# An FFN–attention–FFN kernel: first expert layers ahead of the second, weights asked for in another order, 62 more small products at the head

## The chip, the cores and the metric

The kernel runs on the 8 NeuronCores of one Trainium2 chip, one batch element (512 tokens of 256 values) on each, and the cores exchange nothing. The time is the device time in microseconds of the slowest core. Below, PE is TensorE (PEld its weight loads), DVE is VectorE, ACT is ScalarE, POOL is GpSimd and SP is the engine that issues most DMAs.

## The reference

```python
x = L0_attn_x                                   # (8, 512, 256) float32
x = x + 0.5 * ffn(layernorm(x))                 # f = 0, "the first part"
x = x + attention(layernorm(x))                 # 4 branches, 16 heads
x = x + 0.5 * ffn(layernorm(x))                 # f = 1, same weights
# ffn: in each group of 32 tokens every one of 128 experts chooses one token
logits = einsum('bntd,des->bntes', grouped, Wc) + bc + tie
perm = (logits == max(logits, axis=tokens))
permuted = einsum('bntd,bntes->bnesd', grouped, perm)
inner = relu(einsum('bnesd,esdf->bnesf', permuted, W1) + b1)      # 256 -> 32
result = einsum('bnesf,esdf->bnesd', inner, W2) + b2              # 32 -> 256
out = einsum('bnesd,bntes->bntd', result, perm)
```

## The kernel before, in words

Every engine has its program written out by hand; semaphores join them, and the order of the lines is the order of the work.

**Head of PE** (L712 to L717): 60 products of 16 columns (`FILL`, L64 and L714), then 9 of 512 columns (`keep_warm`, L492) on a zeroed tile, which compute nothing; then `ffn(0)`. There `turn_xn` (L501) transposes the normalized tokens, L508 and L512 make the logits, L520 turns the choice, `gather` (L529) picks the tokens of the experts in two halves of 32 products, and ACT and DVE copy them to SBUF (L245, L361).

**Head of DVE**: statistics of both halves of x (L329, L332), and only then the normalization of the first half (L341), so the first transpose on PE waits for the landing of the second half of x.

**Expert layers.** The 128 experts are taken in four quarters g. `first_layer(g)` (L545 to L557) is 32 float32 products, 64 records in the profile; DVE adds the bias (`hidden`, L366), PE turns the result (`turn_hidden`, L564), ACT applies relu (L250), `second_layer(g)` (L567 to L578) is 16 products, 32 records, into two PSUM banks; DVE turns each bank (`turn_blocks`, two of L373). Banks are used in pairs, so `second_layer(g)` for g of 2 and 3 waits for the `turn_blocks` of g-2. `tokens_own(t)` (L581, L582) starts the sums of the output rows, `expert_rows` (L378) and `to_tokens` (L588) finish them. PE's order before is that of L592 to L609, given in the diff; DVE's is L381 to L388.

**DMA.** SP issues the first half of x, waits for `first` (identity and Wc), then issues W1 in four quarters of 1 MB (b1 behind the first), W2 in four of 1 MB, then the four parts of Wqkv, each behind the second layer of a quarter (`s_yp`), then Wo. ACT issues `first`, the second half of x and the small tensors (L209 to L212). The output is issued by SP at the very end.

**PE's instructions** are themselves brought by DMA while the kernel runs (queue q8 of the profile).

Of the kernel before, what the change touches and what calls it, by code (L numbers as in the profile page):

```python
# [40 lines left out]
NQR = NOCT // OQ  # L41
# [19 lines left out]
WARM = {"stage": (9, 4, 10), "xn": (0, 5, 5), "xT": 2, "end": 2, "tokens": ((2, 2, 5), (2, 2, 2)), "choice": (2, 2), "chosen": 2}  # L61


FILL = 60  # L64

FIRST = {"idf": P, "wc": C * NX}
REST = {"b2": D, "qmask": 2, "kmask": 2, "kshift": 2,
# [3 lines left out]
def macaron(nc, ins, out):  # L71
# [66 lines left out]
    s_first, s_rest, s_x, s_out = sem("first"), sem("rest"), [sem(f"x{h}") for h in range(HALVES)], sem("out")  # L138
# [22 lines left out]
    with block:  # L161
        @block.sync
        def _(sp):

            sp.dma_start(x[:, 0:TH], ins["x"][0:HT].rearrange("(t p) d -> p t d", p=P)).then_inc(s_x[0], 16)
            sp.wait_ge(s_first, 16)
            for g in range(NQR):
                sp.dma_start(w1[:, g * OQ:(g + 1) * OQ], ins["w1"][:, g * OQ:(g + 1) * OQ], max_dma_last_dim=PIECE).then_inc(s_w1[g], 16)
                if g == 0:
                    sp.dma_start(b1[:], ins["b1"], max_dma_last_dim=PIECE).then_inc(s_b1, 16)  # L170
            for g in range(NQR):
                sp.dma_start(w2[:, g * QD:(g + 1) * QD], ins["w2"][:, g * QD:(g + 1) * QD], max_dma_last_dim=PIECE).then_inc(s_w2[g], 16)
            for i in range(DIL):
                sp.wait_ge(s_yp, i + 1)
                sp.dma_start(wqkv[:, i], ins["wqkv"][:, i], max_dma_last_dim=PIECE).then_inc(s_wqkv[i], 16)
            sp.dma_start(wo[:], ins["wo"], max_dma_last_dim=PIECE).then_inc(s_wo, 16)

            for t in range(NT):
                sp.dma_start(bo[t * RB:t * RB + DIL], ins["bo"]).then_inc(s_bo, 16)

            for t in range(NT):
                sp.wait_ge((s_x_act, s_x_dve)[t % 2], (2 * NT, 0)[t % 2] + t // 2 + 1)
                sp.dma_start(out[t * P:(t + 1) * P], x[:, t]).then_inc(s_out, 16)
            sp.wait_ge(s_out, 16 * NT)
# [20 lines left out]
        SET_ALL = 11  # L205
# [109 lines left out]
        def _(dve):  # L315
# [28 lines left out]
            def ffn(f):  # L344

                for h in range(HALVES):
                    n, groups = HALVES * f + h + 1, slice(h * NG // HALVES, (h + 1) * NG // HALVES)
                    logits = PS[:, LG[h], 0:HT].rearrange("p (n t) -> p n t", t=GT)
                    dve.wait_ge(s_logit, n)
                    dve.tensor_reduce(mx[:, groups], logits, AX.X, ALU.max).then_inc(s_mx, 1)  # L350
                    dve.wait_ge(s_mx, n)
                    dve.tensor_tensor(choiceT[:, h * HT:(h + 1) * HT].rearrange("p (n t) -> p n t", t=GT), logits,
                                      mx[:, groups, None].broadcast_to([P, NG // HALVES, GT]), ALU.is_equal
                                      ).then_inc(s_choiceT, 1)
                dve.wait_ge(s_choice_turned, HALVES * f + 2)
                dve.tensor_copy(choice[:, TH:NT].rearrange("p t (x o) -> p t x o", x=X2), PS[:, CH[1], 0:HT].rearrange("p (t o x) -> p t x o", t=TH, x=X2)
                                ).then_inc(s_choice[1], 1)
                for h in range(HALVES):
                    dve.wait_ge(s_gat, HALVES * f + h + 1)
                    for g in range(ACT_GROUPS[h], G):  # L360
                        dve.tensor_copy(by_group[:, h, :, g], PS[:, h * G + g].rearrange("p (t c x o) -> p t c x o", t=TH, c=C, x=X2)  # L361
                                        ).then_inc(s_PT_dve, 1)

                def hidden(g):
                    dve.wait_ge(s_h, NQR * f + g + 1)
                    dve.tensor_tensor(hs[:, g], PS[:, HID[g % 2], 0:OQ * XF], b1[:, g], ALU.add).then_inc(s_hs, 1)  # L366

                by_octet = blocks.rearrange("p n d (g q o x) -> p g o q d x n", g=NQR, q=QD, o=2)

                def turn_blocks(g):  # L370
                    dve.wait_ge(s_yp, NQR * f + g + 1)
                    for o in range(2):
                        dve.transpose(by_octet[:, g, o], PS[:, 2 * (g % 2) + o].rearrange("p (q d s) -> p q d s", q=QD, d=DB)  # L373
                                      ).then_inc(s_blocks, 1)

                def expert_rows(t):
                    dve.wait_ge(s_blocks, 2 * NQR * (f + 1))
                    dve.transpose(z[:, t * G:(t + 1) * G], blocks[:, t * G:(t + 1) * G]).then_inc(s_z, 1)  # L378

                dve.wait_ge(s_b1, 16)  # L380
                hidden(0)  # L381
                hidden(1)
                hidden(2)
                turn_blocks(0)
                hidden(3)
                turn_blocks(1)
                turn_blocks(2)
                turn_blocks(3)  # L388
                for t in range(NT - 1):
                    expert_rows(t)  # L390
                if f == 0:
                    statistics(1, 0)
                expert_rows(NT - 1)
                if f == 0:
                    normalize(1, 0)
                    statistics(1, 1)
                    normalize(1, 1)
                else:
                    for t in range(1, NT, 2):
                        dve.wait_ge(s_sum, NT * f + t + 1)  # L400
                        dve.tensor_copy(x[:, t], PS[:, TOKB[t], 0:D]).then_inc(s_x_dve, 1)
# [85 lines left out]
        def _(pe):  # L487
# [16 lines left out]
            def ffn(f):  # L504
# [40 lines left out]
                def first_layer(g):  # L545
                    pe.wait_ge(s_w1[g], 16)
                    if g >= 2:
                        pe.wait_ge(s_hs, NQR * f + g - 1)
                    for m in range(OQ):
                        at = m * XF  # L550
                        for c in range(C):
                            for k in range(K):
                                xs = k * NOCT + g * OQ + m
                                op = pe.matmul(PS[k * 32:(k + 1) * 32, HID[g % 2], at:at + XF],  # L554
                                               PT[:, c, :, :, xs].rearrange("p x n -> p (x n)"),
                                               w1[:, g * OQ + m, c, k], start=c == 0, stop=c == C - 1)
                    op.then_inc(s_h, 1)  # L557

                def turn_hidden(g):
                    pe.wait_ge(s_hs, NQR * f + g + 1)  # L560
                    if g >= 2:
                        pe.wait_ge(s_hT, NQR * f + g - 1)
                    for q in range(QD):
                        op = pe.transpose(PS[:, HTP[g % 2], q * P:(q + 1) * P], hs[:, g, q * P:(q + 1) * P], idf)  # L564
                    op.then_inc(s_ht, 1)

                def second_layer(g):  # L567
                    pe.wait_ge(s_hT, NQR * f + g + 1)
                    pe.wait_ge(s_w2[g], 16)
                    if g >= 2:  # L570
                        pe.wait_ge(s_blocks, 2 * (NQR * f + g - 1))
                    for q in range(QD):
                        for k in range(K):
                            for o in range(2):
                                op = pe.matmul(PS[k * 32:(k + 1) * 32, 2 * (g % 2) + o, q * D:(q + 1) * D],  # L575
                                               hT[o * XF:(o + 1) * XF, g, q, k * 32:(k + 1) * 32],
                                               w2[o * XF:(o + 1) * XF, g * QD + q, k], start=True, stop=True)
                    op.then_inc(s_yp, 1)  # L578

                def tokens_own(t):  # L580
                    pe.matmul(PS[:, TOKB[t], 0:D], choiceT[:, t * P:(t + 1) * P], b2h[:], start=True, stop=False)  # L581
                    pe.matmul(PS[:, TOKB[t], 0:D], idf, x[:, t], start=False, stop=False)  # L582
# [10 lines left out]
                first_layer(1)  # L593
                turn_hidden(0)
                first_layer(2)
                second_layer(0)
                turn_hidden(1)
                first_layer(3)
                second_layer(1)
                turn_hidden(2)  # L600
                if f == 0:
                    pe.wait_ge(s_set, 11)
                second_layer(2)
                turn_hidden(3)
                tokens_own(0)
                second_layer(3)
                tokens_own(1)
                tokens_own(2)
                tokens_own(3)  # L609
                for t in range(NT):  # L610
                    to_tokens(t)
                    if t < NT - 1:
# [207 lines left out]
```

## Time and profile before

| | us |
|---|---|
| three runs | 139.24, 139.63, 142.71 |
| median | 139.63 |
| the profiled execution | 139.51 |
| its span on the slowest core (7) | 137.5 |
| spans of the eight cores | 131.3 to 137.5 |
| busy on core 7: PE, PEld, DVE, ACT | 118.3, 79.6, 75.7, 34.0 |

The span runs from the first to the last instruction of a core; 139.51 less 137.5 leaves 2.0 us around it. Times in the rows are microseconds from the start of the span. "xN" counts records, and a float32 product with data in both operands has two. "PEclk" is the granted TensorE clock, in tenths of full speed (5 is 1.2 GHz, 9 or more is 2.4 GHz). "issue" is time in which the engine waited for nothing that the profile shows.

### The profile page before, as it was taken

How to read it: one execution, taken by the hardware profiler on the slowest of the kernel's cores; microseconds unless marked ns; L12 is line 12 of the kernel's file. 1: busy time of each engine (PE TensorE's matmuls, PEld its weight loads, DVE VectorE, ACT ScalarE, POOL GpSimd, SP SyncE). 2: the span in 40 equal slices, each digit the busy share in tenths (PEclk: the TensorE clock that was granted, in tenths of full speed). 3: DMA queues.
4: the chain of work that ended last, by engine and by line, in shares of the span. 5: the costliest groups of instructions: out<-in, count | busy, mean ns of one | idle time of the engine just before them, and what ended most of it. 6: DMA issues, size and time to landing. Idle time of an engine off the chain costs nothing.

```text
span 137.5 us, 3826 instructions; the slowest of 8 cores (131.3 to 137.5 us)
## 1 busy us (share of the span) xinstructions
PE 118.3 (86%) x1732; PEld 79.6 (58%) x1732; DVE 75.7 (55%) x152; ACT 34.0 (25%) x72; POOL 4.7 (3%) x16
## 2 busy tenths in 40 slices
PE   6949987539289989999999999999899987999891
PEld 5226655426035624699789888877445665655620
DVE  0270424116055798249959688376345434289992
ACT  1321053101011023710110536631553153111020
POOL 7050000000000000000000000000000000000000
PEclk9995599995955999999999999999999999999998
DMA  3899999999939886000000000000000000000013
GB/s 106 200 242 322 322 353 332 330 319 281 303 89 244 179 268 264 0 2 0 5 0 0 0 5 0 5 5 0 2 0 0 0 5 5 5 0 5 0 38 114
DMA packets 8083, 14.95 MB, mean 109 GB/s; under 512 B 370, under 2 KB 1540, under 8 KB 8068
## 3 DMA queue, kind: packets, MB, share of 16 engines
q1 hardware_dynamic: 7504, 13.92, 33.5%
q10 hardware_dynamic: 564, 0.80, 2.2%
q8 instruction: 13, 0.21, 0.6%
q14 instruction: 2, 0.02, 0.0%
HBM read 14.20 MB, written 0.52 MB: 107 GB/s over the span
## 4 chain that ended last, share of the span: by engine, by line
PE 72%; DVE 12%; issue 7%; DMA 4%; ACT 3%; ACTq 1%
PE PS L575 8%; PE PS L554 7%; PE PS L643 6%; PE PS L667 6%; PE PS L621 6%; PE PS L492 5%; DVE back L378 4%; PE PS L512 4%; DMA x<-in_x 4%; PE PS L529 3%; PE PS L684 3%; DVE pool_b L373 3%; PE PS L693 3%; PE PS L630 3%; PE PS L564 3%
## 5 line engine op out<-in xcount | busy, mean ns | idle before, releaser
L373 DVE STREAM_TRANSPOSE pool_b<-PS 128x512 f32<-128x512 f32 x16 | 15.7, 1053 | 9.6 <-PE PS L575 9.6
L492 PE MATMUL PS<-idle 128*128 128x512 bf16 x64 | 19.4, 424 | 0.0
L554 PE MATMUL PS<-w,pool_a 128*32 128x64 f32 x512 | 10.5, 236 | 5.8 <-issue 4.0
L575 PE MATMUL PS<-w,hT 64*32 64x256 f32 x256 | 11.5, 443 | 3.7 <-issue 3.2
L554 PEld LDWEIGHTS PS<-w,pool_a 128*32 128x32 f32 x512 | 9.3, 146 | 7.8 <-issue 5.1
L419 DVE TENSOR_REDUCE mw<-PS 128x4 f32<-128x512 f32 x16 | 10.2, 684 | 3.1 <-PE PS L643 2.9
L272 ACT ACTIVATE pool_a<-PS 128x512 f32<-128x512 f32 x16 | 8.6, 596 | 9.5 <-PE PS L667 8.7
L492 PEld LDWEIGHTS PS<-idle 128*128 128x128 bf16 x64 | 5.8, 106 | 8.6 <-issue 5.8
L250 ACT ACTIVATE hT<-PS 128x256 f32<-128x256 f32 x8 | 3.1, 386 | 28.8 <-PE PS L564 28.8
L366 DVE TENSOR_TENSOR back<-PS,b 128x256 f32<-128x256 f32 x8 | 3.4, 420 | 11.0 <-PE PS L554 11.0
L378 DVE STREAM_TRANSPOSE back<-pool_b 128x1024 f32<-128x1024 f32 x8 | 9.3, 1214 | 0.1
L575 PEld LDWEIGHTS PS<-w,hT 64*32 64x32 f32 x256 | 4.5, 118 | 7.8 <-issue 5.8
L643 PE MATMUL PS<-pool_b 32*128 32x128 f32 x128 | 8.6, 282 | 0.0
L667 PE MATMUL PS<-pool_b 32*128 32x128 f32 x128 | 8.5, 283 | 0.1
L621 PE MATMUL PS<-xT,wqkv 128*128 128x128 f32 x64 | 8.1, 280 | 0.3 <-ACT xT L227 0.3
L643 PEld LDWEIGHTS PS<-pool_b 32*128 32x128 f32 x128 | 7.4, 186 | 1.3 <-issue 0.7
L621 PEld LDWEIGHTS PS<-xT,wqkv 128*128 128x128 f32 x64 | 7.5, 192 | 1.0 <-ACT xT L227 0.8
L667 PEld LDWEIGHTS PS<-pool_b 32*128 32x128 f32 x128 | 7.4, 186 | 1.0 <-issue 0.9
L329 DVE BATCH_NORM_STATS2 st<-x 128x6 f32<-128x256 f32 x10 | 3.8, 411 | 6.3 <-DMA x<-in_x 6.3
L350 DVE TENSOR_REDUCE mx<-PS 128x8 f32<-128x256 f32 x4 | 1.7, 424 | 8.7 <-PE PS L512 8.7
L588 PE MATMUL PS<-back,choiceT 128*32 128x256 f32 x64 | 5.1, 391 | 1.4 <-DVE back L378 1.4
L245 ACT ACTIVATE pool_a<-PS 128x512 f32<-128x512 f32 x10 | 5.3, 596 | 3.5 <-PE PS L529 3.5
(77 smaller groups left out, 152.5 us busy)
## 6 DMA issues: line engine op xcount, KB each, us to landing
w<-in_w SPq DMA_DIRECT2D x8, 1024.0 KB, 16.4
wqkv<-in_wqkv SPq DMA_DIRECT2D x4, 768.0 KB, 6.4
wo<-in_wo SPq DMA_DIRECT2D x1, 1024.0 KB, 8.9
b<-in_b SPq DMA_DIRECT2D x1, 512.0 KB, 9.2
out<-x SPq DMA_DIRECT2D x4, 128.0 KB, 1.8
rest<-in_rest ACTq DMA_DIRECT2D x1, 332.5 KB, 6.0
x<-in_x SPq DMA_DIRECT2D x1, 256.0 KB, 4.5
x<-in_x ACTq DMA_DIRECT2D x1, 256.0 KB, 5.4
```

What stands on the lines that cost most here:

```text
L245: act.activation(by_group[:, h, :, g], PS[:, h * G + g].rearrange("p (t c x o) -> p t c x o", t=TH, c=C, x=X2), ACT.Copy).then_inc(s_PT_ac ...
L272: act.activation(prob[:, i % 2, b].rearrange("p s q -> p (s q)"), PS[:, b], ACT.Exp).then_inc(s_exp, 1)
L373: dve.transpose(by_octet[:, g, o], PS[:, 2 * (g % 2) + o].rearrange("p (q d s) -> p q d s", q=QD, d=DB)).then_inc(s_blocks, 1)
L378: dve.transpose(z[:, t * G:(t + 1) * G], blocks[:, t * G:(t + 1) * G]).then_inc(s_z, 1)
L419: dve.tensor_reduce(rows[:, :, :, b * RB], PS[:, b].rearrange("p (c o k) -> p c o k", c=C, o=2), AX.X, ALU.max).then_inc(s_mw[h], 1)
L492: pe.matmul(PS[:, bank], idle[:, 0:P], idle[:], start=True, stop=True)
L512: op = pe.matmul(PS[:, LG[h], 0:HT], wc[:, c], xT[:, c, h * HT:(h + 1) * HT], start=False, stop=c == C - 1)
L554: op = pe.matmul(PS[k * 32:(k + 1) * 32, HID[g % 2], at:at + XF], PT[:, c, :, :, xs].rearrange("p x n -> p (x n)"), w1[:, g * OQ + m, c, k ...
L575: op = pe.matmul(PS[k * 32:(k + 1) * 32, 2 * (g % 2) + o, q * D:(q + 1) * D], hT[o * XF:(o + 1) * XF, g, q, k * 32:(k + 1) * 32], w2[o * X ...
L621: op = pe.matmul(PS[:, QK[i % 2], e * M:(e + 1) * M], wqkv[:, i, c, e * P:(e + 1) * P], xT[:, c, i * M:(i + 1) * M], start=c == 0, stop=c ...
L643: op = pe.matmul(PS[:, b, j * M:(j + 1) * M], qm[b * RB:(b + 1) * RB, i, j // 2, j % 2], km[b * RB:(b + 1) * RB, i, j // 2, j % 2], start= ...
L667: op = pe.matmul(PS[:, b, j * M:(j + 1) * M], km[b * RB:(b + 1) * RB, i, j // 2, j % 2], qm[b * RB:(b + 1) * RB, i, j // 2, j % 2], start= ...
```

## The change

SP does not wait for `first` any more and issues W1 right behind the first half of x; Wqkv and Wo come behind one wait for the third quarter of W2 and not behind the second layers. The head has 122 small products instead of 60. In the first FFN, PE does the first layer of all four quarters and all four turns before the second layer of any, and the `tokens_own` of t = 0 and 2 ahead of the second layer of quarter 2, those of 1 and 3 ahead of that of quarter 3. DVE does its fourth `hidden` before its first `turn_blocks`. The second FFN keeps its order.

```diff
-FILL = 60
+FILL = 122
@@ sync
             sp.dma_start(x[:, 0:TH], ...).then_inc(s_x[0], 16)
-            sp.wait_ge(s_first, 16)
             for g in range(NQR):
                 sp.dma_start(w1[...quarter g...]).then_inc(s_w1[g], 16)
...
+            sp.wait_ge(s_w2[2], 16)
             for i in range(DIL):
-                sp.wait_ge(s_yp, i + 1)
                 sp.dma_start(wqkv[:, i], ...).then_inc(s_wqkv[i], 16)
             sp.dma_start(wo[:], ...).then_inc(s_wo, 16)
@@ vector, ffn
                 hidden(2)
+                if f == 0:
+                    hidden(3)
                 turn_blocks(0)
-                hidden(3)
+                if f == 1:
+                    hidden(3)
                 turn_blocks(1)
@@ tensor, ffn
                 first_layer(2)
-                second_layer(0)
-                turn_hidden(1)
-                first_layer(3)
-                second_layer(1)
-                turn_hidden(2)
                 if f == 0:
-                    pe.wait_ge(s_set, 11)
-                second_layer(2)
-                turn_hidden(3)
-                tokens_own(0)
-                second_layer(3)
-                tokens_own(1)
-                tokens_own(2)
-                tokens_own(3)
+                    turn_hidden(1)
+                    first_layer(3)
+                    turn_hidden(2)
+                    turn_hidden(3)
+                    second_layer(0)
+                    second_layer(1)
+                    pe.wait_ge(s_set, SET_ALL)
+                    tokens_own(0)
+                    tokens_own(2)
+                    second_layer(2)
+                    pe.wait_ge(s_hT, NQR)
+                    tokens_own(1)
+                    tokens_own(3)
+                    second_layer(3)
+                else:
...
```

## Rows read from the trace of the kernel before

**Rows 1.** Page of core 7: granted TensorE clock and DMA in 40 slices of 3.4 us.
```profile
PEclk9995599995955999999999999999999999999998
DMA  3899999999939886000000000000000000000013
```
**Rows 2.** Spans and mean granted clock of two cores.
```profile
core 1: 131.3 us, clock 0.974
core 7: 137.5 us, clock 0.935
```
**Rows 3.** Chain that ended last, core 7: start, length, what.
```profile
1.85 5.36 DMA x<-in_x
...
25.99 3.62 issue
...
34.96 2.67 issue
```
**Rows 4.** Timeline, core 7, head: start, length, engine, line, operation, count.
```profile
1.30 1.77 PE L714 MATMUL PS<-idle 128*128 128x16 bf16 x60 [1.30 <-POOL idle L188]
2.92 4.00 PE L492 MATMUL PS<-idle 128*128 128x512 bf16 x9
...
4.39 0.38 SPq L168 DMA_DIRECT2D w<-in_w  x1
...
7.23 0.75 DVE L329 BATCH_NORM_STATS2 st<-x 128x6 f32<-128x256 f32 x2 [1.02 <-DMA x<-in_x]
...
8.85 1.52 PE L501 MATMUL PS<-first,xn 128*128 128x128 f32 x8 [1.93 <-DVE xn L341]
...
19.83 1.17 PE L529 MATMUL PS<-choice,xn 32*128 32x128 f32 x32 [0.52 <-DVE choice L356]
...
22.46 2.16 PE L554 MATMUL PS<-w,pool_a 128*32 128x64 f32 x128 [0.92 <-ACT pool_a L245]
```
**Rows 5.** Timeline, core 1, the same head (two rows), and DVE on core 2.
```profile
7.54 1.52 PE L501 MATMUL PS<-first,xn 128*128 128x128 f32 x8 [1.22 <-DVE xn L341]
...
17.85 2.16 PE L554 MATMUL PS<-w,pool_a 128*32 128x64 f32 x128 [0.92 <-ACT pool_a L245]
...
5.89 0.72 DVE L329 BATCH_NORM_STATS2 st<-x 128x6 f32<-128x256 f32 x2
```
**Rows 6.** Busy time by stretch, core 7: us, PE, PEld, DVE, ACT, POOL, granted clock, DMA share.
```profile
10.30:17.10 6.80, 6.80 (x17) 4.57 (x17) 1.70 (x4) 0.60 (x1) 0.28 (x1) 0.50 1.01 321
...
37.60:44.40 6.80, 6.24 (x62) 2.98 (x69) 3.88 (x4) 0.77 (x2) 0.00 (x0) 0.50 0.61 166
```
**Rows 7.** Timeline, core 7, expert layers of the first FFN.
```profile
24.92 1.07 PE L554 MATMUL PS<-w,pool_a 128*32 128x64 f32 x54
...
29.61 0.45 PE L554 MATMUL PS<-w,pool_a 128*32 128x64 f32 x10 [3.62 <-issue]
...
37.63 1.10 PE L575 MATMUL PS<-w,hT 64*32 64x256 f32 x14 [2.67 <-issue]
...
39.88 1.96 PE L575 MATMUL PS<-w,hT 64*32 64x256 f32 x32 [0.52 <-issue]
```
**Rows 8.** Timelines, core 1 (two rows), core 3 (two), core 1 (one).
```profile
24.89 0.45 PE L554 MATMUL PS<-w,pool_a 128*32 128x64 f32 x10 [3.37 <-issue]
...
33.99 0.66 PE L575 MATMUL PS<-w,hT 64*32 64x256 f32 x14 [0.86 <-issue]
...
30.91 0.64 PE L554 MATMUL PS<-w,pool_a 128*32 128x64 f32 x10 [4.08 <-issue]
...
37.01 0.66 PE L575 MATMUL PS<-w,hT 64*32 64x256 f32 x14 [0.29 <-issue]
...
37.80 1.09 PE L575 MATMUL PS<-w,hT 64*32 64x256 f32 x32
```
**Rows 9.** DMA queue q8, core 7: whole span, 27.0 to 28.2, 35.0 to 36.2 us.
```profile
q8 instruction: 13, 0.21, 0.6%
...
q8 instruction: 1, 0.02, 4.8%
...
q8 instruction: 1, 0.02, 5.4%
```
**Rows 10.** Timelines, last `turn_blocks` of the first FFN on core 7 and core 1.
```profile
45.43 1.94 DVE L373 STREAM_TRANSPOSE pool_b<-PS 128x512 f32<-128x512 f32 x2 [1.56 <-PE PS L575]
...
39.01 1.95 DVE L373 STREAM_TRANSPOSE pool_b<-PS 128x512 f32<-128x512 f32 x2 [0.29 <-PE PS L575]
```

More of the change, by code:

```diff
@@ L595, in ffn @@
                 first_layer(2)
-                second_layer(0)
-                turn_hidden(1)
-                first_layer(3)
-                second_layer(1)
-                turn_hidden(2)
-                if f == 0:
-                    pe.wait_ge(s_set, 11)
-                second_layer(2)
-                turn_hidden(3)
-                tokens_own(0)
-                second_layer(3)
-                tokens_own(1)
-                tokens_own(2)
-                tokens_own(3)
+                if f == 0:
+                    turn_hidden(1)
[13 more added lines that the diff above has]
+                else:
+                    second_layer(0)
+                    turn_hidden(1)
+                    first_layer(3)
+                    second_layer(1)
+                    turn_hidden(2)
+                    second_layer(2)
+                    turn_hidden(3)
+                    tokens_own(0)
+                    second_layer(3)
+                    tokens_own(1)
+                    tokens_own(2)
+                    tokens_own(3)
                 for t in range(NT):
```

## The prediction, made before the changed kernel was run

> **What bounds the kernel now.** I read the spans of the cores first: core 7 sets the time with 137.5 us, core 1 needs 131.3, at a granted clock of 0.935 and 0.974 [rows 2]. So it matters where the slow core loses what the fast one does not. The slices of the page say it: the clock of core 7 falls to its lower level around 10 us and in two stretches up to 44 us, and the DMA engines are full until about 38 us and busy until 55 [rows 1]. Behind that both are alike: from the end of the last turned block of the first FFN, 45.43 + 1.94 = 47.37 on core 7 and 40.96 on core 1 [rows 10], to the end of the span there are 90.1 and 90.3 us. The whole change acts ahead of that point, so I forecast the point and add 90.1, and 2.0 for what lies around the span (139.51 against 137.5; the median of the runs is 139.63, 0.1 more).
>
> Up to the start of the first layer (FL) core 7 needs 22.46 us, core 1 17.85. The first transpose starts at 8.85 and 7.54; from there it is 13.6 against 10.3 us [rows 4, 5]. The 3.3 us are the clock: on core 7 PE idles 1.93 us ahead of the transposes, and 10.3 to 17.1 us is granted at 0.50, 1.2 GHz [rows 4, 6]; core 1 stays at 2.4 GHz.
>
> From FL on, the chain has two holes marked "issue" on core 7, of 3.62 and 2.67 us [rows 3]. They lie at the same instruction on every core: after record 54 of `first_layer(2)` and after record 18 of `second_layer(1)` [rows 7, 8], in the middle of a run of products where nothing is waited for. Between them are 10 + 32 + 2 + 64 + 18 = 126 products and as many weight loads, with a few waits 256 instructions. The instruction queue brings 13 packets of 16 KB (0.21 MB), one at 27.0 to 28.2 and one at 35.0 to 36.2 us, each some 2.4 us ahead of the end of a hole [rows 7, 9]. My reading: PE's program arrives in pieces of 256 instructions, one ahead, and the next is asked for when PE passes into the last one it has. Under the weight stream that takes long. The piece boundary ahead of the first hole is 128 products earlier, record 56 of the first layers, at FL + 0.95; the hole ends at FL + 7.15, so 6.2 us after the boundary on core 7 (7.0 on the slowest to fetch, core 0). From the end of the first hole to that of the second it is 8.0 us on core 7, 9.1 on core 1, 6.1 on core 3 [rows 7, 8].
>
> **Change by part.** *62 small products.* 62 times 1.77/60 us is 1.83 us [rows 4]. The nine large ones then end at 6.92 + 1.83 = 8.75 at the latest. On core 7 that closes nearly the whole hole ahead of 8.85; where the hole was short (core 1, 7.54) PE comes up to 1.2 us late, or less if the last of them run at the higher clock. Value: clock kept, 3.3 us back on core 7; bounds 0 and 3.3, and a loss up to 1.2 on cores that were fast.
>
> *W1 at once.* SP issued it at 4.39 [rows 4]; now it stands at about 1.2, so 3.2 us earlier. The weights land perhaps 2 us earlier. That is worth nothing while the program pieces, not the weights, end the waits. The price is on the second half of x, which is issued at 1.85 on the other queue and then shares the engines. It landed at 7.21 on core 7 and by 5.89 on core 2 [rows 3, 5]. Bounds 5.9 and 7.2 + 3.8, the upper from the time an instruction packet stood under the weight stream (boundary at 23.4 us, packet at 27.2 [rows 9]). I take 7.7, near the cores where it was late. The first transpose follows 8.85 - 7.23 = 1.6 us later: 9.3. FL = 9.3 + 10.3 + 0.3 (transposes still at the low clock) = 19.9, against 22.46.
>
> Here a page bears on it. By the Trainium skill, "DMA: Bandwidth & Descriptors", Queues, rings and completion order, each DMA engine takes turns between its queues packet by packet. By that the half of x would be stretched and not held up, and the time would be the 137.6 below; by the instruction packet, 3.8 us behind its boundary, it could stand behind a backlog, and the time would be that of rival B, 142.9. I give the row its chance and do not use the page to exclude it.
>
> *Piece boundaries.* 62 products with their loads are 124 instructions, so each boundary falls 62 products earlier in the work. The one at record 56 of the first layers moves to record 30 of the second `gather`, at about FL - 1.5 (19.83 + 1.1 against 22.46 [rows 4]). The next is at record 59 of `first_layer(1)`: PE reaches it at FL + 2.1 and gets the piece at FL - 1.5 + 6.5 = FL + 5.0 (6.5 as mean of 6.2 and 7.0 with the other cores). The next lies 128 products on, in the new order 5 + 2 + 64 + 2 + about 53: late in `first_layer(3)`. It comes 7.9 us later (mean of eight cores, 6.1 to 9.1), at FL + 12.9. The next again is at the start of `second_layer(3)`, at about FL + 20.8.
>
> *New order.* Up to the second hole little is won: the first quarters of the second layer used to fill the time between the holes, and DVE turned their blocks in it. Now all four `turn_blocks`, 1.95 us each [rows 10], come behind `first_layer(3)`. From FL + 12.9: rest of it 0.2, `hidden` 0.4 and two turns 0.7, `second_layer(0)` 1.1 at the high and 1.96 at the low clock [rows 7, 8]: 2.4 to 3.3 with hand-overs. Then DVE's 4 x 1.95 + 0.3 = 8.1 if PE keeps up, 9.5 if the clock is low, which it will be for some time after two holes of 3 and 5 us (it fell behind the old ones too [rows 6]). The end is at FL + 23.4 to FL + 25.7; I take FL + 24.6. The old order had FL + 24.9 on core 7 and FL + 23.1 on core 1. So the new order itself is worth about nothing, with bounds of -1.5 and +2.6.
>
> *Extra waits.* PE's `s_hT` wait stands ahead of two `tokens_own` and `second_layer(3)`; ACT's last relu is done long before, cost nil. DVE's fourth `hidden` ahead of `turn_blocks(0)` delays nothing, as no second layer has run then. SP's wait for the third quarter of W2 holds only Wqkv, Wo and bo behind it; Wqkv is first read past 57 us, and 4 MB from about 31 us on are in by 48 at the rate of now. Cost nil; were that cover gone, each us of lateness would count whole. In the second FFN the boundaries shift too, but there DMA is idle and the holes are under 1 us: 0, within ±0.5.
>
> **Sum** for core 7: FL 19.9 + 24.6 = 44.5 (before 47.37, so -2.9); + 90.1 = 134.6; + 2.0 = 136.6. All cores now have about the same FL, and some will have the later landing of x or the slower fetches: 1.0 for the slowest of eight. **137.6 us**, 1.4% less. About 2% (2.8 us) is what a measurement of this kernel can tell from no change, so this counts as "within".
>
> **Rivals.**
> *A, the pieces come at their shortest* (33%). FL = 19.3 if x is not held up, boundary at 17.8; piece at +5.9 (23.7), the next at +6.1 as on core 3 [rows 8] (29.8), then 2.4 and 8.1 at the high clock: 40.3 + 90.1 + 2.0 = 132.4, with 1 to 2 for the slowest core 133.4 to 134.4. For it: boundary and hole moved 2.5 us earlier against FL, the weights are 2 us earlier. Against it: only one core of eight had 6.1.
> *B, W1 ahead holds up x* (12%), the slower side. If the second half of x lands at 11.0, the first transpose starts at 12.6, 3.9 us after the warm products end; the clock falls as it did on core 7 after 1.93 us, so 13.6 us follow: FL = 26.2. With 24.6, 90.1 and 2.0 it is 142.9. It decides once x lands past 9.1 us: the first transpose is then 1.93 us behind the end of the warm products at 8.75, the same hole as before, and costs the 3.3 again. For it: the instruction packet's wait. Against it: x shared the engines with the first packets of W1 on several cores and was 1.5 us late, not 4.
> *C, the small products do not hold the clock* (10%). The change is then not doing what it can: FL = 9.3 + 13.6 = 22.9, end 22.9 + 24.6 + 92.1 = 139.6, as before. For it: at the head of core 7 all nine large products ran at 427 to 444 ns in spite of 60 small ones before. Against: nine large ones right before the transposes.
> *The forecast* has 45%, its own range 135.8 to 139.5.
>
> **How the numbers follow.** Low end 133.6, inside A; high end 141.5, short of B. Faster by over 2% (below 136.8): all but a sixth of A and a fifth of the forecast, 0.28 + 0.09 = 0.37. Slower by over 2% (above 142.4): most of B, 0.11. Within: 0.52.
>
> **What would show it.** Core 7's clock digit near 10 us not at 5, transposes at 9 to 9.5 us, FL near 20. A hole of 2 to 3 us near record 59 of `first_layer(1)`, one of 4 to 6 us late in `first_layer(3)`, an instruction packet some 2.4 us ahead of each end. Last `turn_blocks` ended at 43.5 to 45.5, then 90.1. Wrong if the holes stay at the old instructions, if a weight landing ends the waits of the expert layers, if FL is past 21.5, or if the rest of the span is not 90 us.

## The result, and the profile after

The changed kernel takes 152.81 us (median of four runs, 152.53 to 153.27) against 140.25 on the same chip: ratio 1.093, interval 1.080 to 1.107. I forecast 137.6 with 133.6 to 141.5, so it went the other way, and further than my slower rival. Some executions of every kernel here are a few per cent longer while one die shows a lower clock; the ratios leave them out, and where too few others remain, none is given. The profiled execution is 152.56 us with a span of 150.7 on core 6, which leaves 1.9 around it. The same two lines as [rows 1], from the page of core 6, a slice now being 3.8 us:

```profile
PEclk9999999995675899599999999999999999999999
DMA  3999999998999600000000000000000000000002
```

All cores are slower, by 11 to 16 us. Spans and mean clock, beside [rows 2]:

```profile
core 1: 142.8 us, clock 0.925
...
core 6: 150.7 us, clock 0.943
core 7: 150.4 us, clock 0.896
```

The chain that ended last on core 6, the pieces that answer to [rows 3] (start, length, what):

```profile
1.82 10.45 DMA x<-in_x
...
30.14 6.24 issue
...
40.95 4.73 issue
...
47.53 3.25 PE PS L577 x64
```

The DMA of the second half of x is on the path for 10.45 us where it was 5.36, and the two holes are 6.24 and 4.73 us where they were 3.62 and 2.67. The timeline shows where they lie. In the changed kernel L328 is the statistics, L503 the transposes, L556 the first layer, L372 the block turns and L590 `to_tokens`; it answers to [rows 4, 7, 10]:

```profile
12.29 0.75 DVE L328 BATCH_NORM_STATS2 st<-x 128x6 f32<-128x256 f32 x2 [6.39 <-DMA x<-in_x]
...
13.91 1.94 PE L503 MATMUL PS<-first,xn 128*128 128x128 f32 x8 [5.33 <-DVE xn L340]
...
28.03 2.12 PE L556 MATMUL PS<-w,pool_a 128*32 128x64 f32 x122 [0.92 <-ACT pool_a L244]
...
36.39 0.44 PE L556 MATMUL PS<-w,pool_a 128*32 128x64 f32 x6 [6.24 <-issue]
...
39.86 1.08 PE L556 MATMUL PS<-w,pool_a 128*32 128x64 f32 x53
...
45.68 0.64 PE L556 MATMUL PS<-w,pool_a 128*32 128x64 f32 x11 [4.73 <-issue]
...
56.77 1.89 DVE L372 STREAM_TRANSPOSE pool_b<-PS 128x512 f32<-128x512 f32 x2 [1.02 <-PE PS L577]
...
60.00 0.64 PE L590 MATMUL PS<-back,choiceT 128*32 128x256 f32 x8 [3.33 <-DVE back L377]
```

The holes are at record 58 of `first_layer(1)` (122 less 64) and at record 53 of the 64 of `first_layer(3)`. That is within one record of where the count of 256 instructions put them (59 and about 53). Their lengths are not what I gave. Read in three stretches, core 6 against my forecast for the slow core: start of the first layers (FL) 28.03 for 19.9 (+8.1); from there to the last turned block, 58.66, 30.6 for 24.6 (+6.0); from there to the end of the span 92.1 for 90.1 (+2.0). These 16.1 us are the whole difference between the spans of 150.7 and 134.6.

Why x is late shows in the packets. DMA queues of core 6: first 4.2 to 7.2 us, then 7.2 to 11.5 (packets, MB, share of the 16 engines). q1 is SP's queue, q10 ACT's, which carries the second half of x, issued at 1.8 us; q8 brings PE's program.

```profile
q1 hardware_dynamic: 259, 0.53, 90.1%
...
q1 hardware_dynamic: 401, 0.78, 60.2%
q10 hardware_dynamic: 318, 0.40, 34.5%
q8 instruction: 1, 0.02, 2.0%
```

For three microseconds not one packet of q10 runs, though its load was issued at 1.82 us. In the kernel before, the same core and stretch (4.2 to 7.2 us) had

```profile
q10 hardware_dynamic: 183, 0.36, 74.0%
```

The late x costs the clock of the head as well. The logits of core 6 (L514), beside the same products on core 1 of the kernel before, which ran at 2.4 GHz:

```profile
17.78 3.78 PE L514 MATMUL PS<-xT,first 128*128 128x256 f32 x8
```
```profile
10.05 1.99 PE L512 MATMUL PS<-xT,first 128*128 128x256 f32 x8
```

The clock row of core 6 shows no 5 there and so misses it, and its mean of 0.943 is too high; on the other seven cores 0.50 is granted from 9.9 to 12.3 us on, in the hole ahead of the transposes, until 20.8 to 24.8 us. From the first transpose to the first layers it takes 13.2 to 14.6 us on all eight cores, where 10.3 was at the high clock.

The clock has a price behind the head too. Stretches of core 6 (us, PE, PEld, DVE, ACT, POOL, granted clock, DMA share, GB/s), beside [rows 6]:

```profile
33.20:40.00 6.80, 3.61 (x82) 2.61 (x85) 0.85 (x2) 0.41 (x2) 0.00 (x0) 0.50 0.85 229
...
43.50:50.30 6.80, 4.62 (x71) 2.53 (x78) 1.20 (x2) 0.77 (x2) 0.00 (x0) 0.50 0.99 318
...
60.50:63.90 3.40, 3.40 (x20) 0.66 (x20) 2.81 (x7) 0.89 (x3) 0.00 (x0) 0.50 0.00 0
```

Each of these stretches at 1.2 GHz begins in a hole or right after one: the two of the program, and one of 3.33 us ahead of `to_tokens`. Before, `tokens_own` filled that last one (0.62 us idle there on core 7); the new order has it done earlier.

### The profile page after: what moved, and what is told of

It reads as the page before. It is cut to its first block, busy times and chain, and to the rows that moved or that the text cites. A ratio compares the mean times of both kernels' runs of the same rounds, so it can differ in the third digit from the quotient of the medians.

```text
span 150.7 us, 3949 instructions; the slowest of 8 cores (142.8 to 150.7 us)
## 1 busy us (share of the span) xinstructions
PE 120.5 (80%) x1794; PEld 82.0 (54%) x1794; DVE 75.8 (50%) x152; ACT 34.1 (23%) x72; POOL 4.5 (3%) x16
## 4 chain that ended last, share of the span: by engine, by line
PE 71%; issue 9%; DVE 8%; DMA 7%; ACT 2%; ACTq 1%
PE PS L556 7%; PE PS L494 7%; DMA x<-in_x 7%; PE PS L577 6%; PE PS L659 5%; PE PS L683 5%; PE PS L637 5%; PE PS L514 4%; PE PS L590 4%; PE PS L531 3%; PE PS L700 3%; PE PS L503 3%; PE PS L566 3%; PE PS L709 3%; DVE pool_b L372 3%
## 5 line engine op out<-in xcount | busy, mean ns | idle before, releaser
L556 PE MATMUL PS<-w,pool_a 128*32 128x64 f32 x512 | 11.1, 240 | 14.1 <-issue 12.3
L494 PE MATMUL PS<-idle 128*128 128x512 bf16 x64 | 20.4, 441 | 0.0
L556 PEld LDWEIGHTS PS<-w,pool_a 128*32 128x32 f32 x512 | 9.6, 146 | 16.5 <-issue 13.7
L372 DVE STREAM_TRANSPOSE pool_b<-PS 128x512 f32<-128x512 f32 x16 | 15.4, 1048 | 5.9 <-PE PS L577 5.9
L271 ACT ACTIVATE pool_a<-PS 128x512 f32<-128x512 f32 x16 | 8.6, 596 | 9.6 <-PE PS L683 8.6
L577 PE MATMUL PS<-w,hT 64*32 64x256 f32 x256 | 9.9, 432 | 0.5 <-ACT hT L249 0.5
L328 DVE BATCH_NORM_STATS2 st<-x 128x6 f32<-128x256 f32 x10 | 3.9, 413 | 12.5 <-DMA x<-in_x 11.3
L503 PE MATMUL PS<-first,xn 128*128 128x128 f32 x24 | 4.5, 328 | 5.5 <-DVE xn L340 5.5
L590 PE MATMUL PS<-back,choiceT 128*32 128x256 f32 x64 | 5.7, 433 | 3.9 <-DVE back L377 3.9
L503 PEld LDWEIGHTS PS<-first,xn 128*128 128x128 f32 x24 | 3.4, 166 | 7.7 <-issue 6.2
## 6 DMA issues: line engine op xcount, KB each, us to landing
wo<-in_wo SPq DMA_DIRECT2D x1, 1024.0 KB, 16.1
```

Source lines behind the costliest of these rows:

```text
L271: act.activation(prob[:, i % 2, b].rearrange("p s q -> p (s q)"), PS[:, b], ACT.Exp).then_inc(s_exp, 1)
L494: pe.matmul(PS[:, bank], idle[:, 0:P], idle[:], start=True, stop=True)
L503: op = pe.transpose(PS[:, t // TH, at:at + P], xn[:, t, c * P:(c + 1) * P], idf)
L590: op = pe.matmul(PS[g * GT:(g + 1) * GT, TOKB[t], 0:D], choiceT[:, n * GT:(n + 1) * GT], z[:, n].rearrange("p d w -> p (d w)"), start=Fals ...
```

## The experiments

"Alone" is the kernel before with one part of the change, "taken back" the changed kernel without it; ratios are to the kernel before. In the last column a ratio well under 1.093 means that the part had cost much in the changed kernel.

| part | alone | taken back |
|---|---|---|
| W1 at once | 1.018 (1.012 to 1.024) | 1.011 (1.005 to 1.016) |
| 122 small products | 0.986 (0.980 to 0.993) | 1.084 (1.075 to 1.093) |
| new order | 1.010 (1.001 to 1.020) | 150.3 us, no ratio |
| Wqkv behind W2's third quarter | 1.004 (0.997 to 1.011) | 1.053 (1.049 to 1.057) |
| all four | 1.093 | |

The four alone add up to 1.8%. The other 7.5% are made where parts meet.

### W1 at once

```diff
-            sp.wait_ge(s_first, 16)
```

> The kernel before with one part of the change: W1 issued at once, without the wait for first. Theory (x is held up by W1): the second half of x lands at 12 to 13 us instead of 6 to 7.7, the first transpose is at 13.8 to 14.7, the first layers start at 27 to 29, both holes stay at record 54 of first_layer(2) and 18 of second_layer(1), and the time is 144 to 147 (139.6 + 5.6 of the head, up to 2 from a lower clock). Rival (the new order or the longer head is what costs): x lands late but this is mostly hidden, time under 142.

Measured: 142.78 us, ratio 1.018. x lands at 11.6 to 12.5 us and FL is 26.9 to 28.3, as the theory says, but the time is less than it expected. From FL to the last block it is only 20.0 to 21.6 us (20.7 to 25.5 before). Core 0, the end of the first hole, and the instruction queue at 37.9 to 39.1 us:

```profile
36.79 0.59 PE L553 MATMUL PS<-w,pool_a 128*32 128x64 f32 x10 [4.94 <-issue]
```
```profile
q8 instruction: 1, 0.02, 4.8%
```

The piece after this hole starts at 38.0, 1.2 us after it; on the kernel before it was 3.7 to 6.6 us. A second hole does not arise. On the mean of eight cores the first layers start 6.9 us later than before (27.7 against 20.8), and the time from there to the last block is 2.3 us shorter (20.7 against 23.0): the late head meets only the end of the weight stream.

### 122 small products

```diff
-FILL = 60
+FILL = 122
```

> The kernel before with 122 small products at the head and nothing else. Theory (program pieces of 256 instructions): the holes move by 62 products, to record 59 of first_layer(1) and record 21 of first_layer(3). The clock is kept at the logits on most cores, first layers start at 19 to 20.5, time 136 to 139. Rival (holes belong to the work at that place, a weight or a port): they stay at record 54 of first_layer(2) and 18 of second_layer(1).

Measured: 138.35 us, ratio 0.986. FL is 18.0 to 21.0. The holes have moved, on core 7:

```profile
20.82 2.12 PE L554 MATMUL PS<-w,pool_a 128*32 128x64 f32 x122 [0.92 <-ACT pool_a L245]
...
27.37 0.44 PE L554 MATMUL PS<-w,pool_a 128*32 128x64 f32 x6 [4.43 <-issue]
...
35.97 1.50 PE L554 MATMUL PS<-w,pool_a 128*32 128x64 f32 x43 [2.80 <-issue]
```

Record 58 of `first_layer(1)` and record 21 of `first_layer(3)`: 62 and 61 products earlier, though nothing there was touched. The rival, that the holes belong to the work at their place, is out.

### The new order, and Wqkv

The diffs are the parts of the change in `ffn` of PE and DVE, and the two lines on `sp.wait_ge` ahead of Wqkv.

> The kernel before with the new order of the first FFN on PE and DVE and nothing else. Theory: the head is as before (first layers at 18 to 23), the first hole stays at record 54 of first_layer(2), the second falls at about record 14 of second_layer(1); all eight DVE block turns come behind first_layer(3), so from the first layers to the last block it is 24 to 27 us instead of 21 to 25.5, and from the last block to the end 92 to 93 instead of 90.1 to 90.9, since tokens_own is done late and the clock falls; time 141 to 144. Rival (the order is neutral, my 0): 138.5 to 140.5.

Measured: 142.63 us, ratio 1.010 with 1.001 at its lower end, so a small loss. From FL to the last block 22.7 to 27.3 us, and from there to the end mostly 91.2 to 92.1 where it was 90.1 to 90.9.

> The kernel before with Wqkv and Wo behind one wait for the third quarter of W2 and nothing else. Theory: nothing waits for them, time within 1 us of before, 138.6 to 140.6. Rival (the denser weight stream from 34 us on makes the later program pieces late): the piece asked for near 37 us comes over 8 us later, the last blocks are 1 to 3 us later, time 141 to 143.

Measured: 140.09 us, ratio 1.004, no difference. But the fourth piece of the program starts at 41.9 to 45.2 us where it was 40.1 to 43.3. No one was waiting for it in this order of work.

### The changed kernel with one part taken back

> The changed kernel with SP's wait for first put back, so W1 is not issued at once. Theory: x lands at 6 to 7.7, first layers start at 18 to 21, holes at record 59 of first_layer(1) and late in first_layer(3); time 137.5 to 141, so that this one line carries 9 us or more of the 13 although it costs 2.5 us when it stands alone. Rival (each part adds its own price, 1.8% for W1): 149 to 151.

Measured: 141.92 us, 10.9 under the changed kernel. FL is 18.0 to 19.3, as forecast with 19.9, and the holes sit within a record of the forecast. But from FL to the last block it is 23.8 to 28.0 us, mean 26.5, not my 24.6, and then 92.1 to 93.0. So with x in time my forecast would still have been 3% low, and most of that lies behind the first layers, where the order acts.

> The changed kernel with Wqkv behind the second layers again. Theory (a program piece is held up by the DMAs already issued when it is asked for): the first hole stays, the piece asked for at its end, near 37 us, comes within 2 us since only the end of W2 is still on its way, so the hole late in first_layer(3) goes; time 146 to 150. Rival (the piece takes its 6 to 8 us whatever is issued): no change, 152 to 153.

Measured: 147.43 us, ratio 1.053. On core 4 of this kernel `first_layer(3)` runs through, and the piece it needs is there, between 37.4 and 38.6 us:

```profile
36.26 0.44 PE L556 MATMUL PS<-w,pool_a 128*32 128x64 f32 x6 [6.14 <-issue]
...
39.73 1.94 PE L556 MATMUL PS<-w,pool_a 128*32 128x64 f32 x64
```
```profile
q8 instruction: 1, 0.02, 4.9%
```

The second hole is gone on all eight cores. A line that is worth 0.4% alone carries 3.6% here (152.81 against 147.43).

The changed kernel shows the same within one run. On cores 1, 3 and 4 the first hole ended just before SP issued Wqkv (at 32.59, 34.67 and 34.24 us, against 34.28, 34.98 and 34.77), and the next piece started 2.1 to 2.5 us after the hole; on the other five cores it was the other way round, and it took 3.6 to 6.9 us. Core 3, the end of the hole, the issue, and the queue at 36.4 to 37.8 us:

```profile
34.67 0.44 PE L556 MATMUL PS<-w,pool_a 128*32 128x64 f32 x6 [5.57 <-issue]
...
34.98 3.06 SPq L174 DMA_DIRECT2D wqkv<-in_wqkv  x4
```
```profile
q8 instruction: 1, 0.02, 5.0%
```

> The changed kernel with the order of before on PE and DVE in the first FFN. Theory: first layers start at 27 to 29, the first hole of 5 to 7 us stays at record 59 of first_layer(1), the second falls into first_layer(3); two or three block turns of DVE are done in it and tokens_own no longer keeps the clock low, so it is 3 to 6 us faster than the changed kernel: 147 to 150. Rival (order has little part, 1% as when alone): 151 to 152.

Measured: 150.3 us (four of five runs 149.5 to 150.4), 2.5 less, just outside the theory's range.

> The changed kernel with 60 small products again. Theory (piece boundaries): the first boundary is then at record 56 of the first layers, near 29 us, its piece comes near 34 us, the hole is in first_layer(2) and ends near 36.5; the second boundary is in second_layer(1) and its piece finds Wqkv already issued, 5 to 7 us, but only some 85 products stand between; first layers to last block 21 to 24 us instead of 22 to 31; time 144 to 148. Rival (the small products have no part, x late is all): 151 to 153.

Measured: 152.22 us, ratio 1.084 (1.075 to 1.093). The theory falls: with the boundaries back at the old records the time hardly moves. From FL to the last block it is 24.4 to 30.5. The second piece is again asked for at 35.7 to 38.1 us and starts at 40.2 to 44.0.

### The pair

> The kernel before with two parts, W1 at once and Wqkv behind W2's third quarter. Theory (the pair makes the surplus): the first hole ends near 37 us as with W1 alone, but the piece asked for there comes 5 to 8 us later instead of 1.2, since Wqkv is already issued at 34; a second hole opens in second_layer(1), time 145 to 149. Rival (the surplus needs the new order): 142.5 to 144, the sum of the two parts alone.

Measured: 148.17 us, ratio 1.061 (1.056 to 1.066), where the two alone make 1.022. From FL to the last block it is 26.3 us on the mean of eight cores, with W1 at once alone 20.7. Core 7, the ends of both holes, and the queue at 44.3 to 45.6 us:

```profile
37.24 0.64 PE L553 MATMUL PS<-w,pool_a 128*32 128x64 f32 x10 [4.72 <-issue]
...
46.82 0.93 PE L574 MATMUL PS<-w,hT 64*32 64x256 f32 x14 [4.33 <-issue]
```
```profile
q8 instruction: 1, 0.02, 5.1%
```

This is the kernel with W1 at once, only that SP issues Wqkv at 34.91 and not behind the second layers. The same piece, asked for at nearly the same time, starts 7.1 us after the hole instead of 1.2. On seven cores a second hole of 1.8 to 4.3 us follows; on core 6, where the piece started at 39.0, none does and its span is 138.8.

### x ahead of W1

```diff
             sp.dma_start(x[:, 0:TH], ...)
+            sp.dma_start(x[:, TH:NT], ...).then_inc(s_x[1], 16)
-            sp.wait_ge(s_first, 16)
...
-            act.dma_start(x[:, TH:NT], ...).then_inc(s_x[1], 16)
```

(The line with `s_first` stands only in the kernel before.)

> The changed kernel, all of it, but the second half of x is issued by SP right behind the first half, ahead of W1, instead of by ACT. Theory (the head is late because x stands behind W1): x lands at 5.5 to 6.5 though W1 is still asked for at once, first layers start at 18 to 20, the holes stay at record 59 of first_layer(1) and late in first_layer(3), time 136 to 141. Rival (W1 at once harms in another way too, by the small tensors or the load on HBM): 145 or more.

Measured: 142.02 us, ratio 1.012 (1.008 to 1.016), the same as with the wait put back. W1 is still asked for at once. Core 2:

```profile
6.73 0.75 DVE L328 BATCH_NORM_STATS2 st<-x 128x6 f32<-128x256 f32 x2 [0.58 <-DMA x<-in_x]
...
18.66 2.10 PE L556 MATMUL PS<-w,pool_a 128*32 128x64 f32 x122 [0.92 <-ACT pool_a L244]
```

So all that W1 at once costs is the place of x behind it. The 142 is a little over the theory's 141; I put that down to the order, as with the wait put back.

> The kernel before with both halves of x on SP and W1 right behind them without the wait for first; 60 small products, old order, Wqkv as before. Theory: x lands at 5.5 to 6.5, first layers start at 17.7 to 18.5 on all cores at the high clock, weights land 1.5 to 2.5 us earlier, spans 131 to 134.5, time 133.5 to 137. Rival (earlier weights make the program pieces later, so what the head wins goes into the holes): 138 to 140.

Measured: 140.17 us, ratio 0.999. The theory falls. x landed at 5.7 to 7.4, on six of eight cores the clock still fell at the logits (FL 19.9 to 22.5), and asking for W1 2 to 3 us earlier was worth nothing.

> As the run with x first on the kernel before, but with 122 small products. Theory: PE comes to the first transpose up to 1.3 us late, and the boundary ahead of the first layers gives the hole in first_layer(1): 1 to 3 us slower than with 60, 135.5 to 139. Rival (the boundaries are better placed with 122, as when the small products were the only part): as fast or faster than with 60.

Measured: 138.45 us, ratio 0.988 (0.984 to 0.993). The rival is right: 122 small products are worth some 1.2% with x first as well. They hold the clock: the eight records of the logits take 1.99 us on all eight cores, where with 60 they take 3.36 to 3.78 on six.

### How much is on its way

W1 and W2 in halves, SP waits for the last but one before it issues the next, and PE waits for both halves of a quarter (not shown):

```diff
+            def ask(dst, src, landed):
+                if len(asked) >= 2:
+                    sp.wait_ge(asked[-2], 16)
+                sp.dma_start(dst, src, max_dma_last_dim=PIECE).then_inc(landed, 16)
+                asked.append(landed)
```

> The kernel before with W1 and W2 in halves of 512 KB, and SP issues a half only when the last but one has landed, so that no more than 1 MB is on its way. Same bytes. Theory (a program piece stands behind what is already issued): packet within 3.5 us of its request, both holes shorter by 1 to 3 us, weights land up to 2 us later; time 135 to 139. Rival (the piece is late because the DMA engines are full, however little is queued): holes unchanged or longer, time 139.5 to 143.

Measured: 150.8 us, ratio 1.075. Neither side is right in full. The first piece comes 0.7 to 3.7 us after its boundary (before 3.6 to 4.8) and the first hole is 0 to 3.4 us. But the weights come so much later that they end the waits, core 0:

```profile
29.44 0.45 PE L566 MATMUL PS<-w,pool_a 128*32 128x64 f32 x11 [3.38 <-issue]
...
35.05 1.96 PE L588 MATMUL PS<-w,hT 64*32 64x256 f32 x32 [5.16 <-DMA w<-in_w]
...
53.43 1.11 PE L588 MATMUL PS<-w,hT 64*32 64x256 f32 x16 [4.05 <-DMA w<-in_w]
```

And the second piece starts 8 to 10 us after the hole on the cores where the first was late, with no more than 1 MB on its way. The length of the queue alone does not explain the wait for a piece.

### Wqkv later still

```diff
-                sp.wait_ge(s_yp, i + 1)
+                sp.wait_ge(s_yp, NQR)
```

> The kernel before with all of Wqkv (and Wo) issued only when the last second layer of the first FFN is done. Theory: the piece asked for at the end of the second hole, 34 to 38 us, comes in 1 to 3 us instead of 5 to 6; no hole follows there now, so little is won, 138.5 to 140.5, and the attention does not wait for Wqkv (issued near 44, first part landed by 49, wanted past 51). Rival (pieces are late whatever is issued): packets as before, 5 to 6 us after the request.

Measured: 140.08 us, ratio 1.000. The fourth piece starts at 36.9 to 39.9 us instead of 40.1 to 43.3, 2.5 to 3.2 us after the second hole, so the rival is out, and as the theory says nothing waited for it.

> As the run before it, with 122 small products. Theory: the piece asked for at 31 to 35 us and the next come sooner, the small holes near product 599 go, and the time falls 0.5 to 1.5 us under that of 122 small products alone: 136.5 to 138. Rival: no gain over it (138 to 139), or a loss if the attention now waits for Wqkv (over 139).

Measured: 136.12 us, ratio 0.973 (0.966 to 0.981), faster than the kernel before, the fastest of all and a little below the theory's range. Slowest and fastest core:

```profile
core 2: 134.2 us, clock 0.949
...
core 7: 130.8 us, clock 1.000
```

The fourth piece starts at 34.2 to 35.9 us, the fifth at 38.0 to 40.8 instead of 43.8 to 46.7 with 122 small products alone. The last block is done at 40.1 to 42.1 instead of 42.4 to 45.6.

> 122 small products, Wqkv behind the last second layer, both halves of x on SP and W1 right behind them. Theory: as x first alone was worth nothing, the same time as without it, 135.5 to 137. Rival (an earlier weight stream now shortens the weights' own waits): 133.5 to 135.5.

Measured: 138.45 us (137.63 to 141.1, four runs), without a ratio. Both sides gave less. It was no gain; more cannot be said.

> 122 small products, Wqkv behind the last second layer, and the new order on PE and DVE. Theory (the order's price is work put behind first_layer(3): four pairs of block turns, 8 us, and tokens_own in front of the last second layer): 1 to 2% slower than with the old order, 137.5 to 139.5, and the stretch from the last block to the end 92 instead of 91 us. Rival (the order's price was only the late pieces): 135.5 to 137.

Measured: 142.13 us, ratio 1.019 (1.010 to 1.028). The order costs 1.019/0.973, some 4.7%, more than either side gave. From FL to the last block it is 25.8 to 27.8 us where it was 21.2 to 23.3, and to the end mostly 92.0 to 92.8 where it was mostly 90.7 to 91.6: on the means 4.2 and 1.0 us. FL is as without it on six cores; on cores 3 and 7, the two slowest, the clock fell at the logits and it is 21.5 and 20.8 against 19.3 and 18.8, so some of the 4.7% may be the head and not the order. Here the first second layer stands behind the second hole, so none of DVE's block turns is done before it.

## Why the prediction was wrong

**W1 at once: the step that failed.** I took 7.7 us for the landing of x, with 11.0 as the upper bound and 12% for that case, rival B. It lands at 12.1 to 13.3, past even that bound. Rival B had the mechanism of the head and the side right; its FL of 26.2 was measured as 27.0 to 29.2. I had the row against me, a packet standing 3.8 us behind its boundary, and set against it that x had only been 1.5 us late beside W1. But then the packets of x had been running before those of W1; now they came after. Putting x ahead on the same queue takes the whole price away (142.02). The Trainium skill, "DMA: Bandwidth & Descriptors", Queues, rings and completion order, has each engine take turns, packet by packet, between the queues that it has work for. From 7.2 us on the trace agrees with it (401 and 318 packets). From 4.2 to 7.2 only one of the two queues ran (259 and none). The trace does not tell whether packets of x stood ready in these three microseconds or had not been made yet, so the mechanism of the delay stays open; that the place behind W1 is its cause is shown.

**Weights 2 us earlier.** I gave this no worth, and rightly so, but it is not true either: the first quarter of W1 took 8.0 us from issue to landing before (core 7) and 9.8 after (core 6), the last quarter of W2 landed at 37.8 and 38.3 us on these cores, and with x ahead the early request moved the time by nothing (0.999).

**122 small products.** Right in the head: alone they give 138.35, and the clock is kept at the logits on six of eight cores. The shifted boundaries of the second FFN, which I put at 0 within 0.5, cost 0.6 us: from the start of its first layers to the end it is 23.5 us instead of 22.9 on the mean of eight cores, with the old order (138.35) as with the new one and x in time (23.4). With the wait for `first` back FL is 18.6 on the mean of eight cores (my 19.9).

**Piece boundaries.** The places were right to within a record. The lengths were not. My 6.5 us from boundary to end of hole was 10 on core 6, my 7.9 from hole to hole 9.3. Over all kernels with the full weight stream a piece asked for between 24 and 31 us started 3 to 8.5 us later; one asked for at the end of a hole between 34 and 38 us started 1.1 to 3.2 us later if no part of Wqkv had been issued (with one exception of 9.0, where it was issued at the same moment), and 3.6 to 8.4 later if it had (except with the new order alone, where six cores show 1.2 to 3.1).

**Wqkv "cost nil".** I named the work that hides its landing and missed what its stream does to the program pieces. I show that the issue of Wqkv delays the piece, not by what mechanism. Alone it is hidden (1.004); where the head is late it is worth 5.4 us, and the pair shows it without the other parts (1.061). This step failed second.

**The new order "worth about nothing".** Undersized: with the head in time it takes 26.5 us from FL instead of 24.6, and 1.8 us more at the end (92.3 against 90.5 on the means). About 0.5 of these are the small products' (above) and 1.3 the order's, since I had not seen that `tokens_own` kept PE busy while DVE turned the last blocks. Its price is work put behind the hole, and it is largest (4.7%) in the kernel where the pieces come soonest.

What stays open: why pieces asked for between 24 and 31 us took anything from 3 to 8.5 us, and why, with the loads limited, some waited 8 to 10 us with no more than 1 MB on its way. Fewer bytes ahead helped the first piece and not the second.

## What to carry to other kernels

Before a large load is asked for early, put the small loads that the start waits for ahead of it on the same queue; here that took the whole price away (142.02 against 152.81 us). Count PE's instructions: under the full weight stream of this kernel the places where its program arrives in pieces are places where it stops, and a few idle products at the head, or loads issued later, move or shorten these stops. Parts of a change that are worth 1 or 2% each can make 9% together, so a step that is called hidden should be priced again with every other step in place.

## What the runs showed of the hardware that was not expected

- A DMA queue whose load was issued at 1.82 us, 0.6 us behind a 1 MB load on another queue, had no packet for 3 us (none against 259 from 4.2 to 7.2 us).
- PE's program comes by DMA in pieces of 16 KB. 62 more products moved the stops by 62 and 61 products. The wait from boundary or hole to the start of a piece ranged from 0.7 to 10 us, and not by the amount on its way alone.
- Loads that nobody waits for cost time in this way: with 122 small products, Wqkv and Wo issued from 38 to 40 us on instead of from 29 to 32 made it 136.12 us against 138.35.
